# Expert rows written to their places by indirect DMA and loaded block by block

## The edit

The projection's biases are worked out earlier and added to the tokens before they are stored; its weights and tokens are loaded during attention. The experts' weights are issued at the head of `mix_experts`. Each token's normed row is written to its four places in DRAM by 32 indirect DMAs (`x_d`, filled with finite numbers during attention, as is `y_d`); the blocks are loaded by plain DMAs on SyncE with 6 buffers. Results are gathered pick by pick, from the pick with the lowest places on, once the last block that holds one of them is stored. One polynomial is fused.

```diff
 def project_heads(...):
+            sp.wait_ge(bias_kept, 3)
+            sp.dma_start(x2_d..., x2[:, :, :]).then_inc(x_stored, 16)
...
+            pool.tensor_tensor(x2[:, :, :], xs[:, :, :], bias[:, :]...broadcast_to([TT, NTILE, D]), ALU.add)
...
 def attend_heads(...):
                 load(sp, b)
+            ch1.load_weights(sp)
+            for d in (y_d, x_d):
+                sp.dma_start(d..., blank).then_inc(ch1.w_loaded, 16)
+            sp.wait_ge(k_summed, NCH * B)
+            ch1.load_rows(sp)
...
 def close_heads(...):
-            sp.dma_start(wo_sb...)
-            sp.dma_start(xs[:, :, :], x2_d...)
-            ew.load(sp)
+            ew.load_small(sp)
...
-                dve.tensor_tensor(y[t % 2][:, :], y_ps[t % 4][0:TT, 0:D], bo_sb[:, :], ALU.add)
-                dve.scalar_tensor_tensor(xs[:, t, :], y[t % 2][:, :], gate[:, 2:3], xs[:, t, :], ...)
+                dve.scalar_tensor_tensor(ch1.xs[:, t, :], y_ps[t % 4][0:TT, 0:D], gate[:, 2:3], ch1.xs[:, t, :], ...)
...
 def mix_experts(...):
-    NX, NY, LAG, AHEAD = 8, 4, 4, 20
+    NX, NY, LAG, AHEAD = 6, 4, 4, 5
...
         def _(sp):
+            ew.load_routed(sp)
+            def load_rows(b):
+                sp.dma_start(xg[b % NX][:, :], x_d[b * SLOT:(b + 1) * SLOT, :]).then_inc(loaded_rows[b % NX], 16)
+            sp.wait_ge(x_stored, 16 * NPICK)
+            for b in range(NX):
+                load_rows(b)
             for b in range(NBLK):
                 sp.wait_ge(y_kept, b + 1)
                 sp.dma_start(y_d[b * SLOT:(b + 1) * SLOT, :], y[b % NY][:, :]).then_inc(y_stored[b % NY], 16)
+                if b + NX < NBLK:
+                    load_rows(b + NX)
...
         def _(pool):
-            for k in range(TOPK):
-                pool.tensor_tensor(whose[:, k], whose[:, k], tokens, ALU.mult)
-            for b in range(NBLK):
-                wait(pool, x_turned, b - NX + 1)
-                pool.indirect_dma_start(xg[b % NX][:, :], None, xn_d, ...row_of[:, b:b + 1]...)
-            pool.wait_ge(y_made, NTILE + NBLK)
-            for k in range(NY):
-                pool.wait_ge(y_stored[k], 16 * len(range(k, NBLK, NY)))
             for t in range(NTILE):
                 for k in range(TOPK):
-                    pool.indirect_dma_start(yg[:, t, k, :], None, y_d, ...place_of[:, t, k:k + 1]...)
+                    pool.indirect_dma_start(x_d, ...place_of[:, t, k:k + 1]..., xn[:, t, :], None).then_inc(x_stored, 16)
+            for k in reversed(range(TOPK)):
+                for j in range(NY):
+                    pool.wait_ge(y_stored[j], stored_to[j == NY - 1])
+                for t in range(NTILE):
+                    pool.indirect_dma_start(yg[k][:, t, :], None, y_d, ...place_of[:, t, k:k + 1]...)
...
         def _(pe):
-                for t in range(NTILE):
-                    mm = pe.matmul(row_ps[:, 0:NBLK], here[:, k, t, :], whose[:, k, t, :], ...)
+            pe.transpose(last_ps[0:TOPK, 0:TT], last[:, :], ident[0:TT, 0:TT]).then_inc(last_turned, 1)
             def turn_rows(b):
-                pe.wait_ge(gathered[b % NX], 16 * (b // NX + 1))
+                pe.wait_ge(loaded_rows[b % NX], 16 * (b // NX + 1))
...
         def _(dve):
-            for k in (13, 11, 9, 7, 5, 3, 1):
-                ch.link(dve.tensor_tensor(flat(pw), flat(pw), flat(s2), ALU.mult))
-                ch.link(dve.tensor_scalar(flat(pw), flat(pw), 2.0 / k, None, ALU.add))
+            for k in (13, 11, 9, 7, 5, 3):
+                ch.link(dve.scalar_tensor_tensor(flat(pw), flat(pw), 2.0 / k, flat(s2), ALU.add, ALU.mult))
...
+            for k in reversed(range(TOPK)):
+                for t in range(NTILE):
+                    dve.wait_ge(gathered[t], taken(t, k))
+                    dve.scalar_tensor_tensor(to[:, t, :], yg[k][:, t, :], share[:, t, k:k + 1], base[:, t, :], ...)
```

More of the change, by code:

```diff
@@ L974, with project_heads @@
 WG = GH * HD1
-def project_heads(nc, wq, bq, affine_in, ident_in, xs, qT, x2_d):
+def project_heads(nc, wq, bq, affine_in, ident_in, wo, bv, bo, gate, xs, qT, x2_d):
     NG = NTILE * H1
@@ L986, in project_heads @@
         affine = sc.sb("affine", [128, 2])
+        wo_sb = sc.sb("wo", [128, CH, D])
+        bv_sb = sc.sb("bv", [128, 2, CH])
+        bsum = sc.sb("bsum", [128, CH])
+        bo_sb = sc.sb("bo", [TT, D])
+        bias = sc.sb("bias", [TT, D])
+        x2 = sc.sb("x2", [TT, NTILE, D])
         xn = sc.sb("xn", [TT, NTILE, D])
@@ L992, in project_heads @@
         scratch = ln_scratch(sc)
-        banks = [sc.ps(f"b{k}", [128, 512]) for k in range(6)]
+        banks = [sc.ps(f"b{k}", [128, 512]) for k in range(7)]
+        o_loaded, summed, bias_made, bias_kept = (sc.sem(n) for n in ("o_ld", "summed", "bias_made", "bias_kept"))
         loaded, v_loaded, x_stored = sc.sem("ld"), sc.sem("v_ld"), sc.sem("x_stored")
@@ L1006, in _ @@
             sp.dma_start(affine[:, :], affine_in).then_inc(loaded, 16)
-            sp.dma_start(x2_d.rearrange("(n p) d -> p n d", p=TT), xs[:, :, :]).then_inc(x_stored, 16)
-            sp.wait_ge(x_stored, 16)
+            sp.dma_start(bv_sb[:, :, :], bv).then_inc(o_loaded, 16)
+            sp.dma_start(wo_sb[:, :, :], wo.rearrange("(c p) d -> p c d", p=128)).then_inc(o_loaded, 16)
+            sp.dma_start(bo_sb[:, :], bo.partition_broadcast(TT)).then_inc(o_loaded, 16)
+            sp.wait_ge(bias_kept, 3)
+            sp.dma_start(x2_d.rearrange("(n p) d -> p n d", p=TT), x2[:, :, :]).then_inc(x_stored, 16)
+            sp.wait_ge(x_stored, 16)
+        @block.gpsimd
+        def _(pool):
+            pool.wait_ge(o_loaded, 48)
+            pool.tensor_tensor(bsum[:, :], bv_sb[:, 0, :], bv_sb[:, 1, :], ALU.add).then_inc(summed, 1)
+            pool.wait_ge(bias_kept, 2)
+            pool.tensor_tensor(x2[:, :, :], xs[:, :, :],
+                               bias[:, :].rearrange("p (a d) -> p a d", a=1).broadcast_to([TT, NTILE, D]), ALU.add
+                               ).then_inc(bias_kept, 1)
         @block.tensor
@@ L1012, in _ @@
             pe.wait_ge(loaded, 48)
+            pe.wait_ge(summed, 1)
+            for c in range(CH):
+                mm = pe.matmul(banks[6][0:TT, 0:D], bsum[:, c:c + 1].broadcast_to([128, TT]), wo_sb[:, c, :],
+                               start=(c == 0), stop=(c == CH - 1))
+            mm.then_inc(bias_made, 1)
             turn_tokens(pe, None, xn, xnT, banks[0:2], ident, xn_ready, turned, turn_kept, turn_kept)
@@ L1033, in _ @@
             layer_norm(ch, xn[:, :, :], xs[:, :, :], *scratch, TT, xn_ready)
+            dve.wait_ge(bias_made, 1)
+            dve.tensor_tensor(bias[:, :], banks[6][0:TT, 0:D], bo_sb[:, :], ALU.add).then_inc(bias_kept, 1)
+            dve.wait_ge(bias_kept, 1)
+            dve.tensor_scalar(bias[:, :], bias[:, :], gate[:, 2:3], None, ALU.mult).then_inc(bias_kept, 1)
             dve.wait_ge(v_loaded, 16)
@@ L1179, in attend_heads @@
         vk = sc.sb("vk", [KT, NV + NK, NKT, HS])
-        k_sq = [sc.sb(f"k_sq{p}", [KT, 4, HS]) for p in range(2)]
+        k_sq = [x.rearrange("p (n c) -> p n c", n=4) for x in (ch1.rows[0:KT, 0:4 * HS], ch1.rows[0:KT, 4 * HS:8 * HS])]
         k_full = [sc.sb(f"k_full{p}", [WG, SK]) for p in range(2)]
@@ L1631, in _, with __init__, load_weights, load_rows @@
                         extra_inverse(t - 1)
-def close_heads(nc, wo, bv, bo, x2_d, qT, xs, gate, ew):
+class HeadsClosing:
+    def __init__(self, sc, wo, x2_d):
+        self.wo_in, self.x2_d = wo, x2_d
+        self.wo = sc.sb("wo", [128, CH, D])
+        self.rows = sc.sb("rows", [128, NTILE * D])
+        self.xs = self.rows[0:TT, :].rearrange("p (n d) -> p n d", n=NTILE)
+        self.w_loaded, self.x_loaded = sc.sem("w_ld"), sc.sem("x_ld")
+    def load_weights(self, sp):
+        sp.dma_start(self.wo[:, :, :], self.wo_in.rearrange("(c p) d -> p c d", p=128)).then_inc(self.w_loaded, 16)
+    def load_rows(self, sp):
+        sp.dma_start(self.xs[:, :, :], self.x2_d.rearrange("(n p) d -> p n d", p=TT)).then_inc(self.x_loaded, 16)
+def close_heads(nc, ch1, qT, gate, ew):
     with ExitStack() as ctx:
         sc = Scope(nc, ctx, "c1")
[L1638 to L1642, removed]
         y_ps = [sc.ps(f"y_ps{k}", [128, 512]) for k in range(4)]
-        w_loaded, v_loaded, x_loaded = sc.sem("w_ld"), sc.sem("v_ld"), sc.sem("x_ld")
-        dve_steps, biased = sc.sem("dve_steps"), sc.sem("biased")
-        projected, with_bias, added = sc.sem("projected"), sc.sem("with_bias"), sc.sem("added")
+        projected, added = sc.sem("projected"), sc.sem("added")
         block = ctx.enter_context(nc.Block())
@@ L1650, in _ @@
         def _(sp):
[L1651 to L1654, removed]
-            ew.load(sp)
+            ew.load_small(sp)
         @block.tensor
         def _(pe):
-            pe.wait_ge(w_loaded, 16)
-            pe.wait_ge(biased, CH)
+            pe.wait_ge(ch1.w_loaded, 48)
             for t in range(NTILE):
-                if t >= 4:
-                    pe.wait_ge(with_bias, t - 3)
```

(147 more changed lines are left out.)

17 lines of the change are left out of this document (6 added, 11 removed).

## The program it belongs to

```python
# closing projection of the second attention
ctx = ctx + DCA_WEIGHT * ctx_dca
x = x + g_xattn[1] * (ctx @ Wo + bo)

# mixture of experts: E = 32, K = 4, I = 128, on the normed tokens
scores = jnp.sqrt(jax.nn.softplus(flat @ router_w.T))
_, idx = jax.lax.top_k(scores + expert_bias, K)
topv = jnp.take_along_axis(scores, idx, axis=1)
topv = topv / (topv.sum(axis=-1, keepdims=True) + 1e-20)
# each chosen expert, and one shared expert without a weight:
g = jnp.clip(x @ wg.T, -7, 7); u = jnp.clip(x @ wu.T, -7, 7)
y = jax.nn.silu(g) * u @ wd.T
```

## The kernel as it stood

| what | us |
|---|---|
| time, median of 3 runs (lowest to highest) | 1919.54 (1918.13 to 1920.22) |
| profiled execution: its own time / its span | 1912.41 / 1910.5 |
| closing projection: first issue to first work of `mix_experts` | 1656.35 to 1679.8 |
| last placing instruction ahead of `picks` ends (`mx_top`, L2085) | 1725.4 |
| first turn of a block (L1919) | 1758.7 |
| last block's output kept (L2004) | 1860.95 |
| first gather of results (L1842) to end | 1863.7 to 1910.5 |
| granted TensorE clock, 1725 to 1765 / 1765 to 1861 | 0.52 / 1.00 |

### Its profile

One profiled execution on the slowest core, in us unless ns is written; L12 is line 12 of the kernel. 1 busy time (PEld: TensorE's weight loads), 2 busy tenths in 40 slices (PEclk: granted clock), 3 DMA queues, 4 the chain that ended last, 5 costly groups with the idle time before them and its releaser, 6 DMA issues. The chain is left out here.

```text
span 1910.5 us, 35253 instructions
## 1 busy us (share of the span) xinstructions
PE 1617.6 (85%) x12254; PEld 1307.8 (68%) x12254; DVE 1237.3 (65%) x3488; ACT 975.2 (51%) x1718; POOL 892.4 (47%) x785
## 2 busy tenths in 40 slices
PE   6899999999999997795448999999999998754990
PEld 5688888888888886785224666776666665544870
DVE  3288888888888873555306676766777667465543
ACT  3455555555555552240116777777777776320550
POOL 2265456544665400000246677666676653024636
PEclk9999999999999998898559999999999999865995
DMA  4623332233322217000100000100001000260573
GB/s 152 204 63 95 88 79 65 65 96 88 74 67 65 75 25 250 23 1 29 45 16 17 18 18 18 34 18 18 18 18 34 18 2 2 91 237 21 169 138 96
DMA packets 90054, 126.54 MB, mean 66 GB/s; under 512 B 11203, under 2 KB 71267, under 8 KB 89414
## 3 DMA queue, kind: packets, MB, share of 16 engines
q1 hardware_dynamic: 80038, 105.18, 18.6%
q0 software_dynamic: 4368, 11.41, 2.9%
q10 hardware_dynamic: 5520, 8.26, 1.2%
HBM read 99.60 MB, written 25.22 MB: 65 GB/s over the span
## 5 line engine op out<-in xcount | busy, mean ns | idle before, releaser
L533 ACT CAST a_pT_hi<-a_t 125x512 fp32r<-125x512 f32 x336 | 175.3, 595 | 276.7 <-PE a_t L482 276.7
L1557 DVE TENSOR_SCALAR_CACHE_REDUCE a_probs<-a_s 112x500 f32<-112x500 f32 (+1 forms) x384 | 246.2, 665 | 37.9 <-PE a_s L1389 37.6
L1412 PEld LDWEIGHTS a_t<-a_ident,a_probs 112*125 112x125 f32 x1536 | 204.6, 188 | 80.4 <-issue 52.3
L581 DVE CUSTOM_DVE_ANT_0 a_probs<-a_s,cx_mask_add 128x500 f32<-128x500 f32 x336 | 216.8, 674 | 49.0 <-issue 48.9
L1412 PE MATMUL a_t<-a_ident,a_probs 112*125 112x112 f32 x1536 | 240.3, 283 | 8.0 <-ACT a_pT L1489 5.7
L594 DVE TENSOR_TENSOR a_pT_lo<-a_t,a_pT_hi 125x512 fp32r<-125x512 f32 x336 | 210.9, 683 | 11.2 <-ACT a_pT_hi L533 11.1
L1585 DVE COPY a_pT<-a_t 125x448 f32<-125x448 f32 x192 | 119.6, 623 | 149.9 <-PE a_t L1412 149.8
L1497 ACT ACTIVATE a_probs<-a_probs,a_row_min 112x1484 f32<-112x1484 f32 x128 | 197.4, 1542 | 16.7 <-DVE a_row_min L1580 16.7
L555 ACT ACTIVATE a_probs<-a_probs,a_row_min 128x1500 f32<-128x1500 f32 x112 | 175.6, 1568 | 18.7 <-DVE a_row_min L586 18.7
L42 POOL TENSOR_TENSOR cx_cT_hi<-cx_rawT,cx_ones 128x1500 fp32r<-128x1500 f32 x16 | 43.0, 2687 | 278.4 <-DMA cx_raw<-in_ctx 278.4
L482 PEld LDWEIGHTS a_t<-a_ident,a_probs 128*125 128x125 f32 x1344 | 163.4, 187 | 12.0 <-ACT a_probs L555 3.6
(11 more groups left out here) (369 smaller groups left out, 3803.3 us busy)
## 6 DMA issues: line engine op xcount, KB each, us to landing
ew_routed<-in_expert_w SPq DMA_DIRECT2D x4, 3072.0 KB, 23.9
cx_rawT<-in_ctxT SPq DMA_DIRECT2D x16, 750.0 KB
cx_raw<-in_ctx SPq DMA_DIRECT2D x16, 750.0 KB
a_rawT<-in_ctxT SPq DMA_DIRECT2D x16, 750.0 KB, 4.2
y_d<-mx_y SPq DMA_DIRECT2D x59, 128.0 KB, 2.3
cx_q_raw<-q_d SPq DMA_DIRECT2D x16, 448.0 KB, 14.7
c_raw<-o_d SPq DMA_DIRECT2D x4, 1792.0 KB, 9.0
qT<-inv_d SPq DMA_DIRECT2D x16, 256.0 KB, 4.6
```

The lines of the kernel that those rows point to most:

```text
L533: act.copy(pT_hi[unit][:, 4 * f:4 * f + 4, r * RT:(r + 1) * RT], t_ps[f][0:KT, :].rearrange("p (k t) -> p k t", t=RT)).then_inc(turn_hi, 1)
L581: ins = dve.tensor_tensor_reduce(probs[s % 2][:, keys], s_ps[c][:, 0:CK], cx.mask_add[p][:, keys], -SCALE, BIG, ALU.add, ALU.min, part_min ...
L1412: mm = pe.transpose(bank[0:KT, r * TT:(r + 1) * TT], probs[u % 2][:, r, TILE[j] * KT:(TILE[j] + 1) * KT], ident[0:TT, 0:TT])
L1557: dve.tensor_scalar(probs[p][:, r, first + lo:first + CK], s_ps[0:TT, r, lo:CK], -SCALE, BIG, ALU.mult, ALU.min, accum_out=part_min[:, p, ...
```

## Forecast, written ahead of the run

The prediction took TensorE to bound the blocks at 1.63 us a step before, and a load ring of 3.75 us after. Terms of -3, -28 and +112 us sum to +81, so about 2000 us, range 1965 to 2032.

## On the chip

Change in run time: +4.4%.

The kernel became slower: 2004.18 us (median of 4 runs, 2000.88 to 2006.03) against 1918.84 us, a ratio of 1.0445 with a 95% interval of 1.0426 to 1.0464. The profiled execution spans 2003.8 us against 1910.5.

The account below looks back on a forecast made before the run.

Parts of the forecast that it names:

- the stages that were to get shorter: Ahead of and behind the blocks: the blocks start some 3 us earlier and the tail saves 28 us.
- The blocks were to start some 3 us earlier: Ahead of the blocks: about 15 us saved, and 33 us from places to first turn replaced by 45 us.
- The closing projection: Ahead of the blocks: no more waiting while SyncE issues weights inside the projection's block, saving about 11.5 us.
- the polynomial: Ahead of the blocks: the shorter polynomial saves 3 us.
- the way from there to the first turn: From places to first turn: 32 scatters of 39.4 us, landing about 3, load 2.3; 45 us replace 33 us.
- The tail was to save 28 us: Behind the blocks: gathers move under them, 32 additions of 0.51 us stay; tail from 49.6 to about 21 us.
- The ring: In the blocks: turn, kept output, store issue, load issue and landing take 3.75 us instead of 1.63, +112 us over 53 blocks.
- Six buffers were to help no more than one: In the blocks: load issued mid-step and needed at the next step's start, with six buffers as with one.
- the other side: In the blocks: loads land within a step's slack, steps stay 1.63 us, kernel about 1889 us; chance of faster 0.09.

## Looking back

### Why the forecast of 2000 us came true

The main cause of the slowdown is the place at which the rows of a block are asked for. The changed kernel issues the load of block b+6 behind the store of block b, and ScalarE keeps the output of b (copies it out of PSUM) in the same step in which it keeps the turned (transposed) rows of b+5. The load therefore leaves in the middle of one step and is needed at the start of the next. The blocks then wait in a closed ring: turn, kept output, store issued, load issued, load landed, next turn. A step took 4.02 us instead of 1.63, and 53 such steps make 127 us; the blocks lasted 124.9 us longer. Issuing the same loads one block earlier brought the kernel from 2004.2 to 1897.5 us, four blocks earlier to 1880.1 us, below the 1917.1 us that the kernel before took beside them.

The forecast of 2000 us is 4 us from the measured time, and part of that closeness is luck: the blocks lasted 13 us longer than forecast (+124.9 against +112), and the stages that were to get shorter gave 9 us more than forecast (5.6 + 34.8 against 3 + 28).

Point by point:

- **The blocks were to start some 3 us earlier.** In the profiles they start 5.6 us earlier, counted from the end of the attention. The closing projection gives 15.4 us where 11.5 were forecast. SyncE no longer holds the stage while it issues weights, the biases are worked out earlier and each tile has one addition in place of two; what each of these gives was not measured. The way to the last place is 2.2 us shorter, where 3 were forecast for the polynomial, and the way from there to the first turn is 12.0 us longer (45.3 against 33.3), as forecast. The 32 writes of rows follow each other every 1.25 us and take 40.9 us in all, against 39.4 forecast, and the last lands in 2.5 us, where about 3 were forecast.
- **The tail was to save 28 us.** It saved 34.8 us. A group of eight additions takes 3.26 us, 0.41 us each, not the 0.51 us that the forecast took from three that depend on each other, so 32 of them take 13 us, not 16.4; the first group starts 1.4 us before the last output is kept; and from the last addition to the end it is 3.1 us where the forecast left about 5.
- **The ring was to take 3.75 us, which adds 112 us.** The mechanism is right. The ring measured 3.64 us in its quietest steps and 4.02 as a mean, so the term came out at 127 us over 53 steps; it was too small by 15 us. As means, turn to kept output took 1.17 us (forecast 1.1), the way to the load's issue 0.39 (forecast 0.3 to 0.45), the landing 2.42 (forecast 2.3), and the way to the next turn 0.04 (not in the sum). Two things made the landing longer than in the quiet step: the gathers that now run beside the blocks (with the gathers held back behind the blocks, the last 20 steps took 3.90 instead of 4.29 us, 8 us in all), and single landings of 2.7 to 3.3 us at a median of 2.2 with no gather near them. All of these fall together with a packet of an instruction queue; whether that is their cause was not tried.
- **Six buffers were to help no more than one.** The kernel before, with eight buffers and its own indirect gathers, took 2107.8 instead of 1917.1 us once a gather had to wait for the output kept six blocks earlier. So a late issue costs with eight buffers too, and without any plain load; the kind of DMA only sets how long the ring is (5.25 us a step with the gathers, 4.02 with the loads). The forecast's words hold only for this place of the issue: six buffers allowed five steps of distance, and with the loads issued four blocks earlier they were enough for 1.64 us a step.
- **If loads landed within the slack of a step, it was to be about 1889 us.** This was the other side, and its condition was a step at 1.63 us. With that step restored by earlier issue the kernel took 1880.1 us, 37 us below the kernel before where this side had 31, so the gains of the rest of the change had been read about right.

A rule of the Trainium skill bears on this: in "DMA: Bandwidth & Descriptors", section "Rules for kernel authors", a DMA is to be issued early and its semaphore waited on late, since then the fixed cost overlaps with compute. The runs agree: with the same loads, 4.02 us a step at one step of distance, 2.11 at two, 1.64 at five.

The same page of the Trainium skill, in the section "Anatomy of one DMA — SWDGE (gpsimd) path", fits one issued from GpSimd as 2.0 us and a variable part of bytes over 436 GB/s; an estimate by it is 2.3 us for 128 KB as for 112 KB. The trace has 2.2 us at the median for the loads of 128 KB, which SyncE issues, and 2.5 us for the indirect writes of 112 KB from GpSimd, somewhat above the estimate.

### What to carry to other kernels

Count for each load how many steps lie between the event that releases its issue and its use, and divide the whole ring (event, issue, landing, use, event) by that number; if the quotient is above the step of the bound engine, the ring is the new bound, however many buffers there are. Leave room: with two steps of distance the quiet ring of 3.64 us gives 1.82, and the step came out at 2.11; with five it gives 0.73, and the step was TensorE's own 1.64. Where one queue issues stores and loads, a load must not stand behind a wait that it doesn't need: here the buffer was free five steps before the output whose store stood ahead of the load. And look at such a loop before giving a change up for its result: a few lines of order turned a change that costs 4.4% into one that gains 2%.

### What the runs showed of the hardware

- Putting the load ahead of the store on one queue gave more than the 0.36 us of the issue that stood ahead: the mean step fell by 0.63 us (4.02 to 3.39), as the load also landed in 2.18 instead of 2.42 us as a mean; over the last 20 steps, most of them beside gathers, the step fell by 0.77 us (4.29 to 3.52).
- Each addition of 112 x 256 on VectorE has a length of 0.48 us in both kernels. Eight that don't depend on each other start every 0.40 us, so that they overlap; three that do start every 0.52 us.
- Long landings of 128 KB loads with no gather near (2.7 to 3.6 us at a median of 2.2) all fell together with a packet of an instruction queue: six of six in the changed kernel with its gathers of results held back until the blocks were done, and five of five in the changed kernel before its gathers began. No run shows whether the packets are the cause.
- TensorE's granted clock had a mean share of 0.93 of 2.4 GHz from 1771 to 1840 us of the changed kernel, where the engine was busy for 37.7 us of 69; before, with the engine busy throughout, it was 1.00. Nine of the 53 turns of the ring ran at the lower level, 1.2 GHz: their two matmuls took 0.69 instead of 0.44 us, and the output was kept 1.37 instead of 1.12 us behind the turn's start. So the ring paid about 9 x 0.25 = 2 us in all for the clock.
